# Order of TensorE's work around a weight scale and around GpSimd's groups in a GRU and selective-scan kernel

## The edit

On TensorE, the two matmuls that bring the weight maximum to one row and spread it again (transpose and broadcast) are issued behind tile 0 and tile 1 of the projection of x, where they stood ahead of tile 0. On ScalarE, the three high parts of the weights are made ahead of tiles 4, 5 and 7, where it was 5, 6 and 7. In the scan, GpSimd multiplies by C seven groups in place of eight (group numbers count from 0): group 0, 1, 0 of stages 3, 4, 5 and groups 3, 5, 7, 9 of stage 7. Beside a group of GpSimd's, TensorE spreads C for the group after it, and where GpSimd has both a group and the group two after it, TensorE sums the first only behind that spread and behind the sum of the group between. The first pair's gate product, affine step and output projection are issued later, the three output channels' products all in the last stage.

```diff
--- before.py
+++ after.py
@@ -91,7 +91,7 @@
 SILU_MIN = -80.0
 SILU_OF_STATE, SILU_OF_GATE = 0, (1, 2)
 
-POOL_READS = ((), (), (), (5,), (1,), (2,), (), (1, 3, 5, 7, 9))
+POOL_READS = ((), (), (), (0,), (1,), (0,), (), (3, 5, 7, 9))
 READS = [(P, g) for P in range(PAIRS * K4) for g in POOL_READS[P]]
 READ_AFTER = 4
 
@@ -108,6 +108,11 @@
 
 def read_by_pool(G):
     return G >= 0 and (G // GRP, G % GRP) in READS
+
+
+def summed_late(G):
+
+    return read_by_pool(G) and read_by_pool(G + 2)
 
 
 P_CW, P_CB, P_DTB, P_AL, P_DS, P_G, P_B = 0, 9, 10, 14, 78, 82, 83
@@ -591,7 +596,7 @@
                 elif g % 4 == 0:
                     pool.wait_ge(s[f"b_chunk{g // 4}"], (P * 16, P * 16 + 16, P * 32 + 32)[g // 4])
                 if not early:
-                    pool.wait_ge(s["reduced"], G - (RING - 1))
+                    pool.wait_ge(s["reduced"], G - (RING - 1) + summed_late(G - RING))
                 src = b_chunk[g // 4][:, g % 4 * GC:(g % 4 + 1) * GC]
                 pool.tensor_tensor(view(hb[(st * GRP + g) % RING]), dux(du[b]), view(src), ALU.mult
                     ).then_inc(s["drive_ready"], 2 if G == 1 else 1)
@@ -636,7 +641,7 @@
                             read_out(pool_reads(P * GRP + g - READ_AFTER))
                         if not head and (st, g) == (2, 2):
                             normed(i - 1)
-                        if not head and (st, g) == (2, 7):
+                        if not head and (st, g) == (3, 0):
                             gated(i - 1)
                         if head and (st, g) == (1, 5):
                             bound(SILU_OF_STATE, xc[1])
@@ -1044,7 +1049,7 @@
                 act.activation(gate_slots(t, N_GATE)[:, :, S_X], xg[:, N_GATE, t, :], ACT.Copy).then_inc(s["x_placed"], 1)
 
             act.wait_ge(s["rz_bias_ready"], 1)
-            HIGH_AFTER = (5, 6, 7)
+            HIGH_AFTER = (4, 5, 7)
             for j in range(XTILES):
                 if j in HIGH_AFTER:
                     if j == HIGH_AFTER[0]:
@@ -1302,10 +1307,10 @@
                                 log_var(i - 1, g // 2 - 3)
                             if (st, g) == (1, 9):
                                 rstd(i - 1)
-                            if (st, g) == (2, 3):
+                            if (st, g) == (2, 7):
                                 affine(i - 1)
-                            if (st, g) in ((2, 8), (3, 6), (3, 8)):
-                                result(i - 1, (g // 2 - 2) if st == 3 else 0)
+                            if (st, g) in ((3, 3), (3, 5), (3, 7)):
+                                result(i - 1, (g - 3) // 2)
                         if (st, g) == (3, 7) and not last:
                             act.wait_ge(s["du_ready"], i * 4 + 4)
                             turn(i + 1)
@@ -1369,11 +1374,17 @@
 
 
             pe.wait_ge(s["ident_ready"], 1)
-            pe.wait_ge(s["wmax_step"], 5)
             pe.wait_ge(s["bias_in"], 2)
-            pe.matmul(ps[0:1, 4, 128:256], wmax[:, :], ident[:, :], start=True, stop=True).then_inc(s["wmax_row"], 1)
-            pe.wait_ge(s["wmax_step"], 6)
-            pe.matmul(ps[:, 5, 128:129], ones_row[:, :], wmax_all[:, :], start=True, stop=True).then_inc(s["wmax_spread"], 1)
+
+            def largest_weight_row():
+
+                pe.wait_ge(s["wmax_step"], 5)
+                pe.matmul(ps[0:1, 4, 128:256], wmax[:, :], ident[:, :], start=True, stop=True).then_inc(s["wmax_row"], 1)
+
+            def largest_weight_spread():
+
+                pe.wait_ge(s["wmax_step"], 6)
+                pe.matmul(ps[:, 5, 128:129], ones_row[:, :], wmax_all[:, :], start=True, stop=True).then_inc(s["wmax_spread"], 1)
 
             def xproj(j, k):
 
@@ -1393,6 +1404,10 @@
                     if j == 0:
                         pe.wait_ge(s[f"xn_ready{k}"], B)
                     xproj(j, k)
+                if j == 0:
+                    largest_weight_row()
+                if j == 1:
+                    largest_weight_spread()
 
             def weights_low(t, gate, tiles=range(KC)):
 
@@ -1636,12 +1651,14 @@
                         opening = head and (st, g) == (0, 0)
                         if g == 0:
                             pe.wait_ge(s["parts_ready"], P + 1)
-                        if read_by_pool(G - 2):
+                        if read_by_pool(G - 2) and not summed_late(G - 2):
                             pe.wait_ge(s["pool_readout"], pool_reads(G - 1))
                             reduce(st, g - 2)
                         if not opening:
                             pe.wait_ge(s["readout_ready"], dve_reads(G))
-                        if not read_by_pool(G):
+                        if read_by_pool(G):
+                            spread(g + 1, st)
+                        elif not read_by_pool(G - 1):
                             spread(g, st)
                         if not opening:
                             if (st, g) == (0, 1) and not head:
@@ -1650,6 +1667,9 @@
                                 pe.wait_ge(s["y_drained"], i * 4 + 2)
                             if not read_by_pool(G - 1):
                                 reduce(*((st, g - 1) if g else ((st - 1) % K4, GRP - 1)))
+                            if summed_late(G - 2):
+                                pe.wait_ge(s["pool_readout"], pool_reads(G - 1))
+                                reduce(st, g - 2)
 
                         if ahead and g == 0:
                             dt_proj(P1, k1, 0)
@@ -1659,7 +1679,7 @@
                             pe.wait_ge(s["dt_read"], P1 * 4 + 4)
                             (in_proj_whole if st % 2 else in_proj_halves)(st // 2, 7, DI, s["gate_done"])
                         if not head:
-                            if (st, g) in ((0, 4), (1, 5), (2, 7), (3, 4)) and ahead:
+                            if (st, g) in ((0, 4), (1, 5)):
                                 pe.wait_ge(s["dt_read"], P1 * 4 + 4)
                             if (st, g) == (0, 4):
                                 centre_hw(i - 1)
@@ -1669,9 +1689,9 @@
                                 centre_rest(i - 1)
                             if (st, g) in ((1, 5), (1, 7)):
                                 var(i - 1, g // 2 - 2)
-                            if (st, g) in ((2, 7), (3, 4), (3, 6)):
-                                out_proj(i - 1, (g // 2 - 1) if st == 3 else 0)
-                                residual(i - 1, (g // 2 - 1) if st == 3 else 0)
+                            if (st, g) in ((3, 2), (3, 4), (3, 6)):
+                                out_proj(i - 1, g // 2 - 1)
+                                residual(i - 1, g // 2 - 1)
                         if g in (8, 9) and not (last and st >= 2):
                             if g == 8:
                                 pe.wait_ge(s["dt_read"], P1 * 4 + 4)
```

## What the kernel has to compute

```python
x = x + L0(gn(x))         # GRU over the 196 tokens of each image, 384 channels
x = x + L1(gn(x))         # selective scan in four directions

def L0(x):
    xz = einsum('bnc,dc->bnd', seq, Wx) + bx
    def step(h, xz):
        hz = h @ Wh.T + bh
        z, r = sigmoid(xz_z + hz_z), sigmoid(xz_r + hz_r)
        n = tanh(xz_n + r * hz_n)
        h = (1 - z) * n + z * h
    return hs @ Wp.T

def L1(x):
    xh, z = split(x @ in_proj_w.T)
    xc = silu(conv3x3(xh) + conv_b)           # 192 channels
    dts, Bs, Cs = split(x_proj(four directions of xc))
    def step(h, ...):                          # state of 16 per channel
        h = h * exp(d * A) + (d * u) * B
        y = sum over n of h * C
    y = layernorm(sum of the four directions) * g + b
    return (y * silu(z)) @ out_proj_w.T
```

## The kernel as it stood

| what | value |
| --- | --- |
| time, median of 3 runs | 815.29 us (814.41 to 815.48) |
| time of the profiled execution | 815.0 us, span 813.3 us on the slowest core (core 5) |
| spans of the 8 cores | 807.4 to 813.3 us |
| busy share of the span: TensorE, VectorE, ScalarE, GpSimd | 83%, 67%, 54%, 48% |
| start of step 0 of the recurrence | 33.72 us |
| VectorE busy in 580 to 620 us | 39.48 of 40 us |
| GpSimd busy in 580 to 620 us | 39.37 of 40 us |
| VectorE busy in 740 to 780 us | 37.63 of 40 us |
| one drive on GpSimd (L596), mean | 1.85 us |
| one scan of a group on VectorE | 1.78 us (two halves: 1.83 us) |
| one oc of the output projection on TensorE (L1620, L1622, L1626) | 0.85 + 0.83 + 0.82 us |

### One profiled run, no edit

The page is one execution under the profiler, slowest core; times in us unless marked ns, Lnnn a source line. Parts: engine busy times, 40 slices in busy tenths (PEclk is TensorE's granted clock), DMA queues, the critical chain, the costliest instruction groups (busy, mean ns, idle before and its releaser), DMA issues.

```text
span 813.3 us, 32238 instructions; the slowest of 8 cores (807.4 to 813.3 us)
## 1 busy us (share of the span) xinstructions
PE 675.9 (83%) x13466; PEld 555.8 (68%) x13466; DVE 547.5 (67%) x1602; ACT 436.2 (54%) x1790; POOL 392.5 (48%) x624
## 2 busy tenths in 40 slices
PE   0888888888888888888889985978888879887788
PEld 0778777877877777787777775746455457564456
DVE  6455555555555555555546654699999999999972
ACT  3454444444444444444433332477878778778752
POOL 5366531221221222222211121279999999999970
PEclk9899999999999999999999995889999999999999
DMA  8200000000000000000000000087455554644520
GB/s 256 78 4 4 3 4 4 4 4 4 4 4 4 5 4 4 4 5 3 4 4 4 4 4 2 11 231 240 160 162 149 192 131 159 197 119 158 139 70 30
DMA packets 10406, 52.26 MB, mean 64 GB/s; under 512 B 2356, under 2 KB 4500, under 8 KB 7316
## 3 DMA queue, kind: packets, MB, share of 16 engines
q1 hardware_dynamic: 9972, 50.19, 20.5%
q10 hardware_dynamic: 288, 0.01, 0.0%
HBM read 48.49 MB, written 1.71 MB: 62 GB/s over the span
## 4 chain that ended last, share of the span: by engine, by line
PE 48%; POOL 15%; DVE 13%; ACT 10%; issue 10%; DMA 3%; SPq 0%; POOLq 0%; ACTq 0%; DVEq 0%
PE ps L1401 20%; PE ps L1409 14%; POOL arena L596 10%; DVE arena L941 6%; PE ps L1428 6%; DVE h_parts L828 5%; ACT h_terms L1068 4%; PE ps L1444 2%; ACT h_factors L1066 2%; DMA wh_parts<-b_by_state 2%; ACT ps L1199 2%; PE ps L1567 1%; PE ps L1383 1%; DMA x_sb<-x_seq 1%; PE ps L1494 1%
## 5 line engine op out<-in xcount | busy, mean ns | idle before, releaser
L1401 PE MATMUL ps<-h_parts,wh_parts 128*128 128x24 f16 x4704 | 216.3, 185 | 56.9 <-DVE h_parts L828 56.6
L1401 PEld LDWEIGHTS ps<-h_parts,wh_parts 128*128 128x128 f16 x4704 | 161.8, 96 | 95.8 <-DVE h_parts L828 95.3
L522 POOL TENSOR_SCALAR h_terms<-h_terms 128x12 f32<-128x12 f32 x196 | 49.6, 253 | 337.3 <-DVE h_terms L830 337.3
L1409 PE MATMUL ps<-h_parts,wh_parts 128*128 128x32 f16 (+1 forms) x4704 | 193.5, 181 | 0.0
L941 DVE TENSOR_TENSOR_SCAN arena<-ps,arena 128x392 f32<-128x392 f32 (+1 forms) x134 | 172.9, 1315 | 3.1 <-ACT ps L1199 1.7
L1409 PEld LDWEIGHTS ps<-h_parts,wh_parts 128*128 128x128 f16 x4704 | 160.7, 96 | 0.0
L1567 PE MATMUL ps<-arena,ident 128*128 128x196 f32 (+1 forms) x512 | 150.1, 429 | 10.5 <-POOL arena L605 6.5
L1060 ACT ACTIVATE n_factors<-ps 128x12 f32<-128x12 f32 x196 | 37.7, 193 | 211.0 <-DVE ps L789 211.0
L789 DVE TENSOR_TENSOR_SCAN ps<-rz_factors,ps 128x36 f32<-128x36 f32 (+1 forms) x392 | 85.8, 225 | 88.9 <-PE ps L1409 87.8
L1567 PEld LDWEIGHTS ps<-arena,ident 128*128 128x128 f32 x512 | 88.3, 195 | 35.9 <-POOL arena L605 8.2
L962 DVE TENSOR_TENSOR arena<-arena,ps 128x784 f32<-128x784 f32 x88 | 85.5, 971 | 8.2 <-PE ps L1557 5.4
(11 more groups left out here) (228 smaller groups left out, 1047.8 us busy)
## 6 DMA issues: line engine op xcount, KB each, us to landing
wh_parts<-b_by_state SPq DMA_DIRECT2D x8, 1568.0 KB, 6.4
arena<-b_by_image SPq DMA_DIRECT2D x16, 784.0 KB, 9.2
wx_sb<-b_by_state SPq DMA_DIRECT2D x7, 1568.0 KB, 6.3
arena<-wh SPq DMA_DIRECT2D x3, 576.0 KB, 10.3
wx_sb<-wx SPq DMA_DIRECT2D x3, 576.0 KB, 13.4
z_input<-c_by_state SPq DMA_DIRECT2D x4, 392.0 KB
x_sb<-x_seq SPq DMA_DIRECT2D x3, 392.0 KB, 6.8
c_second<-c_by_state SPq DMA_DIRECT2D x3, 392.0 KB
```

Source lines behind the costliest of these rows:

```text
L1401: pe.matmul(copies(t, gate, m, LOW_COPIES)[:, :, :, S_HIGH], wh_parts[:, 1, gate, k, m * 128:(m + 1) * 128], h_parts[:, k * B:(k + 1) * B, ...
L1409: mm = pe.matmul(copies(t, gate, m, n)[:, :, :, S_LOW:S_HIGH + 1], wh_parts[:, 0, gate, k, m * 128:(m + 1) * 128], h_parts[:, k * B:(k + 1 ...
```

## Forecast, written ahead of the run

Bound by the one chain ahead of the recurrence and by VectorE in the selective scan; -1.8 (start) - 4.4 (waits for C) + 1.0 (readout) + 0.3 (output products) = -4.9 us, so 810.4 us, range 807.8 to 813.2.

## Measured

The kernel needs nearly the same time, 0.44% less.

| | before | changed |
| --- | --- | --- |
| time of the slowest core, median of 20 runs | 814.98 us | 811.28 us |
| ratio, 95% interval | | 0.9956 [0.9938, 0.9974] |
| profiled execution: span of the slowest core, spans of all | 813.3 us, 807.4 to 813.3 us | 808.8 us, 804.1 to 808.8 us |
| mean span of an undisturbed core | 809.6 ± 0.2 us | 806.7 ± 0.3 us |

By the medians the kernel is 3.7 us faster. The last line is a steadier measure, used for the experiments too: in some executions of every kernel cores of a die run at a lower granted clock and take longer, so it is the mean, over the fast executions, of the spans of those cores whose granted clock was at least 0.97, with two standard errors. The kernel before has it from 24 executions of a later session. By it the gain is 3.0 ± 0.3 us.

What follows compares the result with a forecast made beforehand.

Steps and rivals of the forecast that it cites:

- 1.8 us for the start: Chain ahead of the recurrence: tile 0 fills TensorE's hole behind the weight maximum; gain 1.3 to 2.3 us, 1.8 taken.
- 3.1 us net for the scan: Selective scan: 4.4 us less waiting for C, against 1.0 us for one more readout and 0.3 us for output products.
- kept 1.4 us earlier: Start, z tile on ScalarE: kept near 27.5 us, not at 28.91 us, despite two high parts ahead of it.
- less overlap between GpSimd and VectorE: Start: GpSimd's four splits follow the z tile and overlap less with VectorE's low parts; no size given.
- not 2 us: Start, projection of x on TensorE: tiles 3 and 4 expected about 2 us earlier.
- most of the 5.4 us go: Scan, VectorE's six waits for spread C: spread a group ahead and sum behind it remove 4.4 us.
- its way to slower: Output products and late sums delay spreads and GpSimd's six-buffer ring 3 us per two pairs, start gains nothing: 817.5 us; slower 0.04.
- One more readout on VectorE, 1.0 us: Scan: GpSimd gets seven readouts instead of eight, so VectorE gets one more, 0.97 us; GpSimd sheds 1.84 us.
- Output products, 0.3 us given back: Last stage's first half: three output products, 2.5 us of TensorE each, may give back 0.3 us.

Runs made afterwards that it cites:

- the run with a later step 0: Kernel before with one more GpSimd cast of 136 columns ahead of the last two of its four splits; median 815.31 us, ratio 1.0001, mean span 810.1 us.

## Review

### Why the prediction was right in its total and wrong in its parts

The prediction was faster, at 810.4 us with a range of 807.8 to 813.2 us; the time was 811.28 us. The total came out near by luck: the gain of the scan was priced far too high and that of the start too low.

- **Main cause: the start, not the scan.** With the edits of the start alone (the two matmuls of the weight maximum behind the first tiles of the projection, the high parts of the weights at other places) the mean span of the undisturbed cores (those with a granted clock of at least 0.97) was 806.8 ± 0.3 us, against 809.6 ± 0.2 us before, so 2.8 us less. With the scan's edits alone it was 0.6 ± 0.6 us less, and with the whole change 3.0 us less. The prediction had 1.8 us for the start and 3.1 us net for the scan.
- **The start, size of the direct gain: 1.8 forecast, 1.4 measured, by another road.** The prediction had the z tile, from which GpSimd makes the input of step 0, kept 1.4 us earlier, and less overlap between GpSimd and VectorE, without a price. The z tile was kept only 0.4 us earlier: tile 3 came 1.05 us earlier and not 2 us, and two high parts of 1.2 us each, not 1.0 us, now stand ahead of the z tile. The overlap was the greater part: GpSimd's subtraction of 136 columns fell from 1.49 to 0.45 us once a gap opened between VectorE's low parts.
- **The start, what the prediction lacked altogether: about 1.4 us more.** It priced the start by its shift of step 0. But with the start alone the mean granted clock rose from 0.977 to 0.980, which is 4.9 us less at its lower level, and that, at the 0.22 to 0.28 us that each such us goes with among the cores of one kernel, is an estimate of 1.1 to 1.4 us. Two places are seen. In 28 to 60 us the granted clock averaged 0.91 over 24 cores of three kernels with the old start, and 0.97 over 40 cores of five with the new one, 15 of them never below 1.00; TensorE's idle time right ahead of step 0 fell from 2.39 to 2.07 us, and the recurrence on the mean of these cores from 496.2 to 495.3 us (0.9 ± 0.8 us), though the one profile of the start alone has 496.2 us. And late in the scan, where nothing was edited in that run, TensorE has the same gap of 2.4 us before and after, but the clock fell in it on eight of eight cores before and on three of eight with the start alone: eight matmuls behind it took 4.59 us and 2.90 us. Why an earlier start spares a core such a fall was not shown; the run with a later step 0 moved it by only 0.56 us and does not tell.
- **The step that failed: "most of the 5.4 us go", 4.4 us taken.** This is what VectorE was to wait less for C, which TensorE spreads over the partitions. In the last stage the waits fell as reasoned, from 3.5 to 5.1 us to 1.3 us, which is 3.2 us on the mean of eight cores; the 5.4 us were those of the slowest core, and three cores had only 3.8 us. But the prediction counted the waits that were there and did not ask where the new choice of groups would make one. With group 0 of stage 3 on GpSimd, TensorE's stream holds the sum of group 0 ahead of the spread for group 2, and GpSimd reaches that product only after its drive 4, ahead of which a SiLU product of 1.45 us stands in this stage. VectorE then stood 2.2 to 2.9 us, on two cores 1.0 us more, 2.9 us on the mean, where before it waited only 0.9 us for ScalarE some groups later. With group 5 in its place, and nothing else different, the mean core took 804.7 us instead of 806.7 us, so this one digit costs 2.0 ± 0.5 us. At the head of stage 5, with the same order but no SiLU product, TensorE's gap was 1.30 us and VectorE did not wait; that the SiLU product makes the difference was not tried. The prediction named waits of 3 us for the spreads as its way to slower, but gave them to the output products and the late sums; by its own terms that way ends at 810.4 + 1.8 + 6 = 818.2 us, not at 817.5 us.
- **One more readout on VectorE, 1.0 us:** the row is 0.97 us long, as taken; it was not tried by itself.
- **Output products, 0.3 us given back:** not tried by themselves. None of VectorE's remaining waits in the last stage stands beside a product; the 1.32 us that stay are at the last group, behind the sum of group 9. With all sums of GpSimd's groups late that wait goes, but the last readout to the end grows from 18.65 to 19.9 us.
- **Late sums** (TensorE sums GpSimd's group behind the next spread): without them, the spread still a group ahead, the mean core took 807.8 us, 1.1 ± 0.4 us more than with them. The last stage's waits were then 1.4 us on four cores and 3.1 us on the four whose clock fell near 780 us, so the spread ahead does most of the work there.

The clock enters in the scan as well. A gap of 2.74 us on TensorE at the head of stage 3 ended with the granted clock at 0.50, on all eight cores, and the sum behind it took 2.95 us where it takes 1.51 us at 1.00; with the scan's edits alone the clock did not fall there on five of eight cores, and VectorE's wait was 1.2 us on them. These are the 1.2 GHz and 2.4 GHz levels. The Trainium skill, in "TensorE: Matmul & The Clock Gate", section "HAM oscillation — how this bites in real kernels", tells of a kernel whose waits for data made TensorE throttle again, so that each next stretch started cold; the trace agrees for a wait on GpSimd, with 2.95 us against 1.51 us.

### What to carry to other kernels

When work is moved to a slow engine, walk the consumer's instruction stream at every place it is moved to: an in-order engine that must sum the moved group stands still until the slow engine has got to it, and all that is queued behind (here the next spread) is late, although the stage looked free before. Count too what else the slow engine has to do at that place. A wait removed in one stage is counted only together with the waits that the same edit makes elsewhere; here 3.2 us and 2.9 us nearly cancelled. Where TensorE's gaps are a few microseconds long, a shift of the work ahead of them can be worth more than itself, and one profile does not give its price, so look at the granted clock over all cores and all executions: the one profile of the scan's edits alone read 2.1 us less in the scan, where all executions together gained 0.6 us.

### What the runs showed of the hardware

GpSimd's rows beside VectorE read as waiting, not as slow running: a cast of 136 columns took 1.31 us while VectorE ran two-input parts of 1.45 us each, and 0.29 us directly after the last of them; a subtraction took 1.49 us and 0.45 us. VectorE's part beside the short subtraction took 1.65 us instead of 1.45 us. The Trainium skill, in "SBUF — State Buffer", section "SBUF: two separate sides", says that the port pair that VectorE and GpSimd share is an exclusive lock held for a whole instruction; the trace agrees, as GpSimd's subtraction got through in a gap of 0.25 us.

A gap of TensorE does not by its length alone make the clock fall: after 2.4 us at the same place in the last stage the eight matmuls behind it took 4.6 us on all eight cores of the kernel before; with the start alone changed they took that on three cores and 2.90 us on five.

Not expected and left open: the first tiles of the projection took 1.3 us each and the later ones about 0.7 us, before and after the change alike, with a granted clock of 1.00 in the rows of both. In the kernel before, 11 matmuls fell into 22 to 24 us and 18 into 24 to 26 us (core 3); in the changed kernel, core 7, 9 and 10 did, and then 13 into 1.76 us of work in 26 to 28 us:

```profile
22.00:24.00 2.00, 2.00 (x11) 1.00 1.00 364
24.00:26.00 2.00, 2.00 (x18) 1.00 0.64 157
```

So the fast tiles did not come earlier with the projection: it started 4.1 us earlier, counted from the first sum of the statistics, and tile 3 was kept only 1.05 us earlier.
